# An adaLN attention and feed-forward layer on eight cores: the row maxima are subtracted by four 32-row-group products a batch, the softmax sums are formed by four 32-column groups of one bank

## The chip, the cores and the metric

One Trainium2 chip, all eight cores. Each core computes one of the eight batch elements on its own; nothing is exchanged between cores. The metric is device time in microseconds of the slowest core, for one execution of the whole layer. TensorE can run at two clock levels, 1.2 and 2.4 GHz; the profile gives the share that was granted.

## What is computed

For a batch element x of 1024 tokens by 256 features, in float32 (the top-k indices of the reference don't reach the output):

```python
m = layernorm(x) * (1 + ca) + sa                   # sa, ca, ga, sb, cb, gb = silu(c) @ wmod
h = layernorm(m) * ln_scale + ln_bias
q, k, v = (h @ w_down_q.T) @ w_up_q.T, (h @ w_down_kv.T) @ w_up_k.T, (h @ w_down_kv.T) @ w_up_v.T   # 16 heads of 64
q, k = rope(q), rope(k)
attn = softmax(q @ k.T / 8)                        # 1024 x 1024 for each head
x = x + ga * ((attn @ v) @ w_out.T + m)
h = layernorm(x) * (1 + cb) + sb
x = x + gb * (gelu(h @ W1'.T + b1) @ W2'.T + b2)   # W1', W2': weights plus a token-dependent term
```

## The kernel before

The time goes mostly into attention. The heads are taken in eight pairs, and a pair is a **step** p (0 to 7). The two heads of a pair lie on partitions 0 to 63 and 64 to 127. A step has 16 **units** i: 512 queries (a half) against 128 keys. Two units are a **batch** (0 to 7), and a batch has four **slots**, so a step has 32, and the slot number is 4 times the batch plus the place in it. In slots 0 and 1 of a batch `scores(i)` forms the transposed scores of a unit for both heads, in slot 3 `values(i)` adds the exponentials of the two units of the batch before, times v, into bank O. Lists of (slot, what, n) (`STEP` for steps 1 to 6, `FIRST` for step 0, `LAST` for step 7) place the other work of TensorE behind the slot's own, and give VectorE its order.

- **scores(i)** (L671, L676): three products of q and k, split in a high and a low part (fp32r), for each head. One head is a product over 64 rows, so the two heads make a pair on two 64-row groups of the array. Then one more pair per unit, L676, adds the negative row maxima of the queries: `spread`, which holds ones in a few rows of each 64, times `mrows`, whose first row of each 64 holds the head's negative maxima and the rest zeros. So each unit ends in two banks with scores less the maxima.
- **max1, max2** (L482): q_high times k_high, a pair, into two banks of M, of which VectorE takes the maxima (L1140, then L1144 over the parts). They belong to this step (max2, slots 1, 3, 5, 7, 8, 9) or the next (max1). **rows1** (slot 30) and **rows2** (slot 10) transpose the maxima into a bank of T (L489); ScalarE copies them to `top` (L797) and issues the two DMAs to `mrows` (L800).
- **rope** (slots 2, 6, 10, 14, L438): six full-array products of 512 columns into two banks of M, for q and k of the next step. VectorE turns them (L1121 to L1125), ScalarE takes the high part (L764), VectorE the low one, `low()` (L1133).
- **sum** (slots 2 and 6, L496): the sums of the exponentials of the step before. GpSimdE has added the exponentials of a half up in `acc` (L1018), and ones times `acc` sums over the partitions: two products of 64 columns for a half, in one bank of T. ScalarE copies the bank to `sums` (L807), SyncE's `finish` spreads a row of it by DMA over the partitions of `cs`, VectorE inverts (L1148), two more DMAs bring the inverse to `rb`, and VectorE multiplies (L1153, `normalise`).
- **v** (L465): in step 0 two of the 16 pieces of v, slots 18 and 22, in banks of T. In step 7 there is no rope and no max1, but **column** (slot 19, L506), which forms the sums of the last step's first half out of `acc`, **inverse** (22, L517), **out** (23, L529) and **turn** (31, L540).

Two rings of PSUM banks tie the engines together. **M** has three banks (maxima, rope, and the tail), freed by VectorE. **T** has four (scores, rows, sum, v, turn), freed by ScalarE: a unit of T waits until the unit four places before it has been taken. ScalarE turns each score bank into exponentials `Pt` (L870, ring of eight), in the order of T, and does in between the copies named above and, behind the third exponential of batch 6, `neighbours()` (L753), four small copies of weights for the step after the next. The step-independent tail after the loop is the output projection and the feed-forward layer.

## Time and profile before

| | us |
|---|---|
| median of three runs | 516.93 (515.29 to 517.12) |
| the profiled execution | 513.47 |
| its span, slowest core (core 5) | 511.6 |
| spans of the eight cores | 507.5 to 511.6 |
| granted TensorE clock, mean of a core | 0.976 to 0.987 |
| busy: TensorE, weight loads, VectorE, ScalarE, GpSimdE | 489.1, 303.3, 331.8, 242.2, 337.4 |

Of the span, about 63 us are setup (modulation, layer norms, down projections), 368 us are the eight steps, and some 80 us the tail. In rows of the timeline the shape "64*128 64x512" is a product over 64 rows with 128 weight columns, "128*64" one over 128 rows with 64 columns, and "x2" the number of records in a row. A float32 product has two records, an fp32r product one.

### The profile page before, as it was taken

To read this page: it belongs to the slowest core of one execution; us is meant where nothing else is said; L and a number is where in the kernel's file an instruction comes from. 1 tells how busy PE (TensorE), PEld (TensorE's weight loads), DVE (VectorE), ACT (ScalarE), POOL (GpSimd) and SP (SyncE) were. 2 spreads that over 40 slices of the span, in tenths; PEclk is the share of its full clock that TensorE was granted. 3 is DMA by queue.
4 is the path that set the end of the run, shared out by engine and by line. 5 is a ranking of instruction groups with operands and counts; after the bars stand their busy time and mean duration, and the time that the engine had idled before them with its cause. 6 is when DMAs were issued, how large, how long until landed. Compare 5 with 4: busy or idle time off the path is not lost.

```text
span 511.6 us, 7889 instructions; the slowest of 8 cores (507.5 to 511.6 us)
## 1 busy us (share of the span) xinstructions
PE 489.1 (96%) x2848; PEld 303.3 (59%) x2848; DVE 331.8 (65%) x597; ACT 242.2 (47%) x480; POOL 337.4 (66%) x273
## 2 busy tenths in 40 slices
PE   4899989999999999999999999999999899899997
PEld 4676455455555545555554555555454575789997
DVE  3678877567766876776787677678765114957342
ACT  1264454554455455445545544554545315466360
POOL 2249455795887789688878978977798837402100
PEclk8599989999999999999999999999999999999999
DMA  7600200001410010120001011000102100000001
GB/s 208 187 2 0 104 1 2 1 2 42 141 79 35 16 45 2 44 53 2 31 17 49 0 43 42 2 32 17 39 2 83 44 1 0 1 1 1 22 22 41
DMA packets 12326, 18.58 MB, mean 36 GB/s; under 512 B 5504, under 2 KB 9088, under 8 KB 11776
## 3 DMA queue, kind: packets, MB, share of 16 engines
q1 hardware_dynamic: 11344, 16.44, 10.7%
q10 hardware_dynamic: 944, 1.64, 1.0%
q8 instruction: 23, 0.38, 0.3%
q14 instruction: 15, 0.12, 0.1%
HBM read 12.66 MB, written 1.11 MB: 27 GB/s over the span
## 4 chain that ended last, share of the span: by engine, by line
PE 85%; DVE 7%; DMA 3%; ACT 2%; issue 2%; POOL 0%; ACTq 0%
PE O L706 22%; PE T L671 16%; PE M L438 10%; PE M L482 7%; PE T L676 5%; PE M L529 5%; PE M L555 5%; DVE mxp L1140 4%; PE T L555 3%; PE T L496 3%; DMA VS<-in_w_mod 2%; PE T L465 2%; PE M L412 1%; PE O L587 1%; ACT Pt L870 1%
## 5 line engine op out<-in xcount | busy, mean ns | idle before, releaser
L1018 POOL TENSOR_TENSOR acc<-acc,Pt 128x512 f32<-128x512 f32 x192 | 244.9, 1297 | 56.2 <-ACT Pt L870 46.4
L1140 DVE TENSOR_REDUCE mxp<-M 128x1 f32<-128x512 f32 x256 | 162.2, 685 | 75.1 <-PE M L482 74.8
L870 ACT ACTIVATE Pt<-T 128x512 f32<-128x512 f32 x256 | 134.8, 602 | 107.7 <-PE T L676 106.7
L706 PE MATMUL O<-Pt,Vp 128*64 128x512 f32 x512 | 123.2, 602 | 0.0
L706 PEld LDWEIGHTS O<-Pt,Vp 128*64 128x64 f32 x512 | 32.3, 136 | 59.1 <-issue 50.5
L482 PE MATMUL M<-k_high,q_high 64*128 64x512 f32 x256 | 62.1, 445 | 1.4 <-DVE k_low L1133 1.4
L1018 POOL TENSOR_TENSOR acc<-Pt 128x512 f32<-128x512 f32 x32 | 46.1, 1462 | 17.7 <-ACT Pt L870 17.7
L482 PEld LDWEIGHTS M<-k_high,q_high 64*128 64x128 f32 x256 | 30.5, 184 | 45.7 <-issue 20.4
L671 PE MATMUL T<-q_high,k_high 64*128 64x512 f32 x256 | 55.3, 410 | 0.0
L676 PE MATMUL T<-mrows,spread 64*128 64x512 f32 x256 | 53.2, 393 | 0.9 <-DMA mrows<-top 0.9
L671 PE MATMUL T<-q_high,k_low 64*128 64x512 f32 x256 | 53.1, 394 | 0.0
L671 PE MATMUL T<-q_low,k_high 64*128 64x512 f32 x256 | 53.1, 394 | 0.0
L941 POOL TENSOR_TENSOR rstd<-ve,neg_half 128x4 f32<-128x4 f32 (+1 forms) x8 | 9.2, 1147 | 61.8 <-DVE ve L1054 61.8
L671 PEld LDWEIGHTS T<-q_high,k_high 64*128 64x128 f32 x256 | 24.9, 186 | 16.6 <-issue 7.2
L676 PEld LDWEIGHTS T<-mrows,spread 64*128 64x128 f32 x256 | 26.6, 186 | 6.2 <-DMA mrows<-top 1.3
L671 PEld LDWEIGHTS T<-q_high,k_low 64*128 64x128 f32 x256 | 26.5, 186 | 4.8
L671 PEld LDWEIGHTS T<-q_low,k_high 64*128 64x128 f32 x256 | 26.5, 186 | 3.9
L529 PE MATMUL M<-wo,VS 128*128 128x256 f32 x128 | 28.6, 381 | 0.0
L529 PEld LDWEIGHTS M<-wo,VS 128*128 128x128 f32 x128 | 24.1, 190 | 5.6 <-issue 2.6
L912 ACT ACTIVATE hid<-T,b_t 128x256 f32<-128x256 f32 x32 | 13.3, 465 | 20.4 <-PE T L555 20.4
L764 ACT ACTIVATE q_high<-M 128x512 fp32r<-128x512 f32 x14 | 8.4, 598 | 25.8 <-DVE M L1125 25.8
L1125 DVE TENSOR_TENSOR M<-M,swapped 128x512 f32<-128x512 f32 x28 | 19.6, 699 | 1.0
(172 smaller groups left out, 727.7 us busy)
## 6 DMA issues: line engine op xcount, KB each, us to landing
Vp<-VS SPq DMA_DIRECT2D x8, 512.0 KB, 3.1
rb<-inverse_sums SPq DMA_DIRECT2D x14, 256.0 KB, 4.1
w_sb<-in_w SPq DMA_DIRECT2D x2, 1024.0 KB, 8.8
xt<-in_x SPq DMA_DIRECT2D x2, 512.0 KB, 8.8
VS<-in_w_mod ACTq DMA_DIRECT2D x1, 1024.0 KB, 15.9
wp<-in_w_pair SPq DMA_DIRECT2D x8, 128.0 KB, 3.9
cos_sin<-in_rope SPq DMA_DIRECT2D x1, 1024.0 KB, 13.0
wo<-in_w_out SPq DMA_DIRECT2D x1, 1024.0 KB, 4.7
```

What stands on the lines that cost most here:

```text
L438: mm = pe.matmul(bank[:, :], weights(w, kind), (c_h, c_l)[m][:, kind, cols], start=(i == 0), stop=(i == len(PASSES) - 1))
L482: pe.matmul(bank[:, :], q_high[p % 2][head(h), t * P:(t + 1) * P], k_high[p % 2][head(h), half * HALF:(half + 1) * HALF], start=True, stop ...
L496: mm = pe.matmul(bank[DH * h:DH * h + DH, :], ones[:, 0:DH], acc[:, p % 2, h, half * HALF:(half + 1) * HALF], start=True, stop=True)
L529: mm = pe.matmul(bank[:, t * D:(t + 1) * D], VS[:, f, (TPQ * q + t) * P:(TPQ * q + t + 1) * P], wo[:, f, :], start=(f == 0), stop=(f == NP ...
L555: mm = pe.matmul(bank[:, cols], of(weights[w], k), of(moving[m], k), start=(k == 0 and i == 0), stop=(k == n - 1 and i == len(PASSES) - 1))
L671: pe.matmul(banks[h][:, :], keys[head(h), kk], queries[head(h), q], start=(n == 0), stop=False)
L676: pe.matmul(banks[h][:, :], spread[head(h), :], mrows[head(h), q], start=False, stop=True)\
L706: mm = pe.matmul(OB[DH * h:DH * h + DH, :], Vp[u][:, k, DH * h:DH * h + DH], Pt[:, (2 * i + h) % P_RING, :], start=(k == 0), stop=(k == NT ...
L870: act.activation(Pt[:, j % P_RING, :], bank[:, :], ACT.Exp, scale=SCALE).then_inc(t_used, 1)
L1018: added = pool.tensor_tensor(sl, Pt[:, (j - 2 + h) % P_RING, :] if k == 1 else sl, Pt[:, (j + h) % P_RING, :], ALU.add)
L1125: dve.tensor_tensor(bank[:, :], bank[:, :], swapped[:, kind, cols], ALU.add).then_inc(m_used, 1)
L1140: dve.tensor_reduce(mxp[:, part, at, m % 2:m % 2 + 1], filled("max", p, n, h)[:, :], AX.X, ALU.max)\
```

## The change

The subtraction of the maxima leaves `scores`. A new `less_maxima(batch)` does it in slot 2, once for the four banks of a batch, ahead of the slot's listed work: four products over 32 rows each (`QUAD`), one for each 32-row group of the array. For this the row DMAs write each head's maxima to two rows of `mrows` (0 and 64 for head 0, 32 and 96 for head 1), and `spread` has ones in each group of 32. The sums of both halves and heads are formed in slot 6 in one bank, four products of 32 columns each, and slot 2 has none; `sums` is half as wide, and four DMAs instead of two bring it to `cs`. In the list of max1 the slot 28 is gone and 20 is new.

```diff
@@ -19,6 +19,7 @@
 S, D = 1024, 256
 H, DH = 16, 64
 R = 128
+QUAD = 32
 HID = 1024
 P = 128
 NP = H // 2
...
@@ -53,23 +54,23 @@
 
 MAX2 = [(slot, "max2", n) for n, slot in enumerate((1, 3, 5, 7, 8, 9), EARLY)]
-MAX1 = [(slot, "max1", n) for n, slot in enumerate((13, 15, 17, 21, 23, 25, 27, 28, 29, 31))]
-SUM = [(2, "sum", 0), (6, "sum", 1)]
+MAX1 = [(slot, "max1", n) for n, slot in enumerate((13, 15, 17, 20, 21, 23, 25, 27, 29, 31))]
+SUM = [(6, "sum", 0)]
 ROPE = [(slot, "rope", n) for n, slot in enumerate((2, 6, 10, 14))]
 LOW, INVERT, NORMALISE = ([(None, what, n) for n in range(count)]
                           for what, count in (("low", 4), ("invert", 1), ("normalise", 1)))
 ROWS1, ROWS2 = [(30, "rows1", 0)], [(10, "rows2", 1)]
-STEP = MAX2[:1] + ROPE[:1] + SUM[:1] + LOW[:1] + MAX2[1:3] + ROPE[1:2] + SUM[1:] + LOW[1:2] + MAX2[3:] + INVERT + \
+STEP = MAX2[:1] + ROPE[:1] + LOW[:1] + MAX2[1:3] + ROPE[1:2] + SUM + LOW[1:2] + MAX2[3:] + INVERT + \
        ROPE[2:3] + ROWS2 + LOW[2:3] + MAX1[:1] + ROPE[3:] + LOW[3:] + MAX1[1:3] + NORMALISE + MAX1[3:9] + ROWS1 + MAX1[9:]
 OWN = [(slot, "max2", n) for n, slot in enumerate((0, 1, 3, 4, 5, 7, 8, 9), MAXIMA // 2)]
 FIRST = OWN[:2] + ROPE[:1] + LOW[:1] + OWN[2:5] + ROPE[1:2] + LOW[1:2] + OWN[5:] + ROPE[2:3] + ROWS2 + LOW[2:3] + \
-        MAX1[:1] + ROPE[3:] + LOW[3:] + MAX1[1:3] + [(18, "v", V_LATE)] + MAX1[3:4] + [(22, "v", V_LATE + 1)] + \
-        MAX1[4:9] + ROWS1 + MAX1[9:]
+        MAX1[:1] + ROPE[3:] + LOW[3:] + MAX1[1:3] + [(18, "v", V_LATE)] + MAX1[3:5] + [(22, "v", V_LATE + 1)] + \
+        MAX1[5:9] + ROWS1 + MAX1[9:]
 
 OWN_LAST = [(slot, "max2", n) for n, slot in enumerate((0, 1, 3, 4, 5, 7), EARLY)]
-LAST = OWN_LAST[:2] + SUM[:1] + OWN_LAST[2:5] + SUM[1:] + OWN_LAST[5:] + \
+LAST = OWN_LAST[:5] + SUM + OWN_LAST[5:] + \
        [(None, "invert", 0), (10, "rows2", 1), (None, "normalise", 0), (19, "column", 0), (22, "inverse", 0),
         (23, "out", 0), (None, "norm", 0), (31, "turn", 0), (None, "spread", 0)]
...
@@ -338,9 +339,11 @@
             def finish(p):
-                sp.wait_ge(t_used, T_AT["sum", p, 1] + 1)
-                for h in range(2):
-                    sp.dma_start(cs[:, h, :], sums[DH * h:DH * h + 1, :]).then_inc(cs_in, 16)
+                sp.wait_ge(t_used, T_AT["sum", p, 0] + 1)
+                for part in range(4):
+                    half, h = part // 2, part % 2
+                    sp.dma_start(cs[DH * half:DH * half + DH, h, :], sums[QUAD * part:QUAD * part + 1, :])\
+                        .then_inc(cs_in, 16)
                 sp.wait_ge(inv_done, p + 1)
                 for h in range(2):
                     sp.dma_start(inv_d[h, :].rearrange("(p j) -> p j", p=P), rc[:, h, :]).then_inc(inv_out, 16)
...
@@ -488,12 +491,13 @@
                 pe.wait_ge(max_done, 2 * p + half + 1)
                 pe.transpose(bank[0:NT, 0:P], mx[:, half, :], ident[:, :]).then_inc(t_ready, 1)
-            def sum_rows(p, half):
-
-                bank = t_bank("sum", p, half)
-                pe.wait_ge(add_done, ADDS * p + (half + 1) * ADDS // 2)
-                for h in range(2):
-                    mm = pe.matmul(bank[DH * h:DH * h + DH, :], ones[:, 0:DH],
+            def sum_rows(p):
+
+                bank = t_bank("sum", p, 0)
+                pe.wait_ge(add_done, ADDS * (p + 1))
+                for part in range(4):
+                    half, h = part // 2, part % 2
+                    mm = pe.matmul(bank[QUAD * part:QUAD * (part + 1), :], ones[:, 0:QUAD],
                                    acc[:, p % 2, h, half * HALF:(half + 1) * HALF], start=True, stop=True)
                 mm.then_inc(t_ready, 1)
...
@@ -669,15 +673,21 @@
                     for n, (keys, queries) in enumerate(terms):
                         for h in range(2):
                             pe.matmul(banks[h][:, :], keys[head(h), kk], queries[head(h), q], start=(n == 0), stop=False)
-                    if k == 0:
+
+                def less_maxima(batch):
+
+                    half = 2 * batch // NT
+                    if 2 * batch % NT == 0:
                         pe.wait_ge(rows_in, 32 * (2 * p + half + 1))
-                    for h in range(2):
-                        pe.matmul(banks[h][:, :], spread[head(h), :], mrows[head(h), q], start=False, stop=True)\
-                            .then_inc(t_ready, 1)
+                    for part in range(4):
+                        bank = TB[T_AT["score", p, 4 * batch + part] % T_RING]
+                        rows = slice(QUAD * part, QUAD * (part + 1))
+                        pe.matmul(bank[:, :], spread[rows, :], mrows[rows, half * HALF:(half + 1) * HALF],
+                                  start=False, stop=True).then_inc(t_ready, 1)
                 if p == 0:
-                    pe.wait_ge(const_set, 6)
+                    pe.wait_ge(const_set, 8)
                     pe.wait_ge(first_lo, 1)
                     pe.wait_ge(late_lo, 1)
                 else:
...
@@ -686,6 +696,8 @@
                     for slot in range(4):
                         if slot < 2:
                             scores(2 * batch + slot)
+                        elif slot == 2:
+                            less_maxima(batch)
                         elif slot == 3 and (p or batch):
                             for i in range(2 * batch - 2, 2 * batch):
...
@@ -796,15 +808,15 @@
                     act.wait_ge(rows_in, 32 * (2 * p + half - 1))
                 act.activation(top[:, half, :], bank[0:NT, 0:P], ACT.Copy, scale=-1.0).then_inc(t_used, 1)
                 act.wait_ge(t_used, T_AT["rows", p, half] + 1)
-                for h in range(2):
-                    act.dma_start(mrows[DH * h:DH * h + 1, half * HALF:(half + 1) * HALF].bitcast(f32),
-                                  top[TPH * h:TPH * (h + 1), half, :].bitcast(f32)).then_inc(rows_in, 16)
-
-            def take_sum(p, half):
+                for unit in range(2):
+                    act.dma_start(mrows[DH * unit:DH * (unit + 1):QUAD, half * HALF:(half + 1) * HALF].bitcast(f32),
+                                  top[:, half, :].bitcast(f32)).then_inc(rows_in, 16)
+
+            def take_sum(p):
                 if p:
-                    act.wait_ge(cs_in, 32 * p)
-                act.activation(sums[:, half * HALF:(half + 1) * HALF], filled("sum", p, half)[:, :], ACT.Copy)\
+                    act.wait_ge(cs_in, 64 * p)
+                act.activation(sums[:, :], filled("sum", p, 0)[:, :], ACT.Copy)\
                     .then_inc(t_used, 1)
             act.wait_ge(low_in, 16 * LOW)
...
@@ -947,9 +959,9 @@
                 pool.tensor_tensor(sl, sl, mod_rows[:, 4:5, :].broadcast_to([P, TPQ, D]), ALU.add).then_inc(biased, 1)
             pool.wait_ge(const_set, 4)
-            for h in range(2):
-                pool.memset(spread[DH * h:DH * h + NT, :].bitcast(f32), 1.0).then_inc(const_set, 1)
-            pool.wait_ge(const_set, 6)
+            for part in range(4):
+                pool.memset(spread[QUAD * part:QUAD * part + NT, :].bitcast(f32), 1.0).then_inc(const_set, 1)
+            pool.wait_ge(const_set, 8)
             def split(full, high, low, done, count):
 
```

Left out are the places that pass the new arguments on, GpSimdE's and VectorE's waits, which follow the new numbering (`T_AT["sum", p - 2, 0]`, `cs_in` at 64 a step), and where `sums` lies in memory.

TensorE in batch 5 of step 0, which holds the second v unit; before, from the first unit's scores (`k_high, q_high` into M are the maxima of slot 21):

```order
L671 MATMUL T<-q_low,k_high 128x512 x2
L671 MATMUL T<-q_high,k_low 128x512 x2
L676 MATMUL T<-mrows,spread 128x512 x2
L671 MATMUL T<-q_high,k_high 128x512 [waits t_used]
L671 MATMUL T<-q_high,k_high 128x512
L671 MATMUL T<-q_low,k_high 128x512 x2
L671 MATMUL T<-q_high,k_low 128x512 x2
L676 MATMUL T<-mrows,spread 128x512 x2
L482 MATMUL M<-k_high,q_high 128x512 [waits m_used] x2
L465 MATMUL T<-wv_h,c_h 128x512 [waits t_used]
```

and in the changed kernel:

```order
L675 MATMUL T<-q_low,k_high 128x512 x2
L675 MATMUL T<-q_high,k_low 128x512 x2
L485 MATMUL M<-k_high,q_high 128x512 [waits m_used] x2
L675 MATMUL T<-q_high,k_high 128x512 [waits t_used]
L675 MATMUL T<-q_high,k_high 128x512
L675 MATMUL T<-q_low,k_high 128x512 x2
L675 MATMUL T<-q_high,k_low 128x512 x2
L485 MATMUL M<-k_high,q_high 128x512 [waits m_used] x2
L686 MATMUL T<-mrows,spread 128x512 x4
L468 MATMUL T<-wv_h,c_h 128x512 [waits t_used]
```

The two subtractions of a pair became one of four, it stands directly ahead of the v unit, and a second pair of maxima (slot 20) stands between the units.

TensorE in batch 1 of step 7, from the maxima of slot 5 to the values; before:

```order
L676 MATMUL T<-mrows,spread 128x512 x2
L482 MATMUL M<-k_high,q_high 128x512 [waits m_used] x2
L496 MATMUL T<-acc,ones 64x512 [waits add_done,t_used]
L496 MATMUL T<-acc,ones 64x512
L706 MATMUL O<-Pt,Vp 64x512 [waits v_in1,o_used,t_used]
```

and in the changed kernel:

```order
L485 MATMUL M<-k_high,q_high 128x512 [waits m_used] x2
L686 MATMUL T<-mrows,spread 128x512 x4
L500 MATMUL T<-acc,ones 32x512 [waits add_done,t_used]
L500 MATMUL T<-acc,ones 32x512 x3
L718 MATMUL O<-Pt,Vp 64x512 [waits v_in1,o_used,t_used]
```

The sums wait for the exponential of the batch's first score bank (`t_used`), which now becomes ready directly ahead of them. The batch before, batch 0, has no sums any more.

## Rows read from the trace of the kernel before

**Rows 1.** The page: busy time by engine, and the chain that ended last by engine.

```profile
PE 489.1 (96%) x2848; PEld 303.3 (59%) x2848; DVE 331.8 (65%) x597; ACT 242.2 (47%) x480; POOL 337.4 (66%) x273
...
PE 85%; DVE 7%; DMA 3%; ACT 2%; issue 2%; POOL 0%; ACTq 0%
```

**Rows 2.** Timeline of TensorE (start us, length us, what), batch 5 of a plain step.

```profile
230.79 1.94 PE L706 MATMUL O<-Pt,Vp 128*64 128x512 f32 x8
232.65 0.50 PE L671 MATMUL T<-q_high,k_high 64*128 64x512 f32 x2
232.99 0.40 PE L671 MATMUL T<-q_low,k_high 64*128 64x512 f32 x2
...
233.45 0.40 PE L676 MATMUL T<-mrows,spread 64*128 64x512 f32 x2
...
234.60 0.40 PE L482 MATMUL M<-k_high,q_high 64*128 64x512 f32 x2
234.93 1.94 PE L706 MATMUL O<-Pt,Vp 128*64 128x512 f32 x8
```

**Rows 3.** The same view, end of batch 1 and batch 2 of that step.

```profile
213.00 1.08 PE L496 MATMUL T<-acc,ones 128*64 128x512 f32 x4
213.90 1.89 PE L706 MATMUL O<-Pt,Vp 128*64 128x512 f32 x8
215.72 0.51 PE L482 MATMUL M<-k_high,q_high 64*128 64x512 f32 x2
...
218.12 0.57 PE L482 MATMUL M<-k_high,q_high 64*128 64x512 f32 x2
218.79 0.51 PE L438 MATMUL M<-c_h,near_h 128*128 128x512 f32 x1
```

**Rows 4.** Timeline of ScalarE, batch 6 to the next step's batch 0.

```profile
238.25 1.58 ACT L870 ACTIVATE Pt<-T 128x512 f32<-128x512 f32 x3 [2.31 <-PE T L676]
...
240.55 0.60 ACT L870 ACTIVATE Pt<-T 128x512 f32<-128x512 f32 x1
...
245.14 1.20 ACTq L800 DMA_DIRECT2D mrows<-top  x2
...
248.06 2.07 ACT L870 ACTIVATE Pt<-T 128x512 f32<-128x512 f32 x4 [2.95 <-PE T L676]
```

**Rows 5.** Timeline of VectorE, batch 2 and batch 7.

```profile
216.25 3.68 DVE L1140 TENSOR_REDUCE mxp<-M 128x1 f32<-128x512 f32 x6 [0.26 <-PE M L482]
...
244.22 0.17 DVE L1144 TENSOR_REDUCE mx<-mxp 128x8 f32<-128x16 f32 x1
```

**Rows 6.** Timeline of TensorE, from rows1 of one step to rows1 of the next, and on.

```profile
199.71 0.27 PE L489 MATMUL T<-ident,mx 128*8 128x128 f32 x1 [0.40 <-ACT Pt L870]
...
243.60 0.54 PE L482 MATMUL M<-k_high,q_high 64*128 64x512 f32 x2
244.53 0.27 PE L489 MATMUL T<-ident,mx 128*8 128x128 f32 x1 [0.40 <-ACT Pt L870]
...
247.64 0.39 PE L676 MATMUL T<-mrows,spread 64*128 64x512 f32 x2
```

**Rows 7.** Timeline of TensorE in step 0, first subtraction and second v unit.

```profile
65.17 0.50 PE L676 MATMUL T<-mrows,spread 64*128 64x512 f32 x2 [0.86 <-DMA mrows<-top]
...
99.26 0.41 PE L482 MATMUL M<-k_high,q_high 64*128 64x512 f32 x2
99.59 0.50 PE L465 MATMUL T<-wv_h,c_h 128*128 128x512 f32 x1
```

**Rows 8.** Timeline of TensorE in step 7, values of batches 0 and 1, and column.

```profile
384.88 1.89 PE L706 MATMUL O<-Pt,Vp 128*64 128x512 f32 x8
...
390.50 1.89 PE L706 MATMUL O<-Pt,Vp 128*64 128x512 f32 x8
...
406.13 1.92 PE L506 MATMUL M<-ones,acc 128*128 128x1 f32 x16 [1.57 <-POOL acc L1018]
```

**Rows 9.** Timeline of GpSimdE in step 7.

```profile
394.45 11.54 POOL L1018 TENSOR_TENSOR acc<-acc,Pt 128x512 f32<-128x512 f32 x8 [0.44 <-ACT Pt L870]
```

More of the change, by code:

```diff
@@ L273, in build @@
         obuf, cos_sin = shared([("obuf", [P, QUARTERS, TPQ, D], f32)], [("cos_sin", [P, 2, S], f32)])
-        h3_l, sums = shared([("h3_l", [P, 2, KD, QT], f32r)], [("sums", [P, S], f32)])
+        sums, h3_l = shared([("sums", [P, HALF], f32)], [("h3_l", [P, 2, KD, QT], f32r)])
         h3_h, Vp0 = shared([("h3_h", [P, 2, KD, QT], f32r)], [("Vp0", [P, NT, P], f32)])
@@ L638, in work @@
                     elif what == "sum":
-                        sum_rows(p - 1, n)
+                        sum_rows(p - 1)
                     elif what == "column":
@@ L877, in _ @@
                             elif what == "sum":
-                                take_sum(p - 1, n)
+                                take_sum(p - 1)
                             else:
@@ L1011, in _ @@
                     elif p > 1:
-                        pool.wait_ge(t_ready, T_AT["sum", p - 2, 1] + 1)
+                        pool.wait_ge(t_ready, T_AT["sum", p - 2, 0] + 1)
                     for h in range(2):
@@ L1146, in invert @@
             def invert(p):
-                dve.wait_ge(cs_in, 32 * (p + 1))
+                dve.wait_ge(cs_in, 64 * (p + 1))
                 dve.reciprocal(rc[:, :, :], cs[:, :, :]).then_inc(inv_done, 1)
```

## Prediction, before the changed kernel was run

> **What bounds the kernel now.** The page first: TensorE is busy for 96% of the span and carries 85% of the chain of work that ended last [rows 1]. Then TensorE's timeline: from the row transpose that ends one plain step to the next one is 244.53 - 199.71 = 44.8 us [rows 6], nearly all dense matmuls. So a gain must come out of TensorE's stream, and a wait put into that stream costs its full length.
>
> The prices are distances between starts. A pair of K=64 products takes (233.45 - 232.99)/2 = 0.23 us, a slot. The first pair behind a values group takes 0.34 (232.65 to 232.99), the last pair ahead of one 0.33 (234.60 to 234.93) [rows 2]. A values group behind sums of the same column form takes 215.72 - 213.90 = 1.82 with the change out of it, and behind 64-row work 232.65 - 230.79 = 1.86 [rows 2, 3]. I read this as 0.10 for each change of form until the array takes it, plus a first weight load that nothing hides: 0.11 for 128 columns, 0.05 for 64.
>
> **Maxima: 64 batches (8 steps of 8).** Removed: two pairs, 0.46. Added: one group of four. The two products of a pair, loads and all, share one slot [rows 2]; if four do likewise, 0.23. But the group has a form of its own, between the 64-row pairs and the values or the rope: one more change, 0.10 + 0.11. Net 0.46 - 0.23 - 0.21 = 0.02 gained a batch. No row shows a 32-row product. The bounds are 0.23 gained (the change is free, as from one pair to another) and 0.21 lost (four products take two slots, the change is paid). I take 0.02, nearest to the rows in which every change of form is paid.
>
> A rule that speaks against this edit stands in the Trainium skill, TensorEngine Tiling (Array Packing), Key Properties: changing the tiling mode drains TensorE. By that rule, the 0.33 and 0.34 of [rows 2] agree. The skill's TensorE: Matmul & The Clock Gate, Part 3, gives 3.07x for four row tiles; an estimate from that page is 0.30 for the group instead of 0.23, over the kernel 4 us more.
>
> **Sums: 7 steps.** Before, two products of 64 columns take 213.90 - 213.00 = 0.90, twice a step [rows 3]. Now four of 32 columns stand in one group. Batch 0 loses the 0.90, and its values have their 64-column load exposed again: 0.86 gained (rounded up). In batch 1 the group is followed by a change, 0.15. Net 0.71 a step if four column groups run as two do; if they need two turns, 0.90 less. The wait for the adds stands where the second half's stood, and nothing waits there. The four DMAs of SyncE in place of two (0.6 each, as the two of 1.20 in [rows 4]) feed a reciprocal behind reductions that end at 219.93, 6.0 after the sums [rows 3, 5]: no cost in a plain step.
>
> **What the moved subtraction does to the waits.** All four banks of T are ready at once, later in the batch. ScalarE's exponentials begin 248.06 - 247.64 = 0.42 behind a pair that is ready, take 0.60, and follow each other by 0.49 (2.07 for four) [rows 4, 6]. Behind the group, whose load is exposed, I take 0.55 from its start M, so that the first ends at M + 1.15 and its bank is TensorE's at M + 1.25. The next batch's scores come at M + 0.44 + 1.87 at the earliest, those of its second unit 0.7 later, and need the fourth exponential at M + 2.7: covered. But a unit of T directly behind the group waits until M + 1.25 against M + 0.44: 0.8 lost. Behind the rope's six products (six slots and their changes, 1.7) it is covered. This leaves three places.
>
> Step 0 has two v units there, in batches 4 and 5. Today they start without a wait, 0.33 behind the maxima (99.26 to 99.59) [rows 7]. +1.6.
>
> Step 7 has no rope: its sums in batch 1 wait 0.8, and its max rows in batch 2 too.
>
> Batch 7 of all steps but the last: rows1 now starts 244.53 - 243.60 = 0.93 behind the last maxima, held by VectorE's reduction that ends at 244.39, though the trace names ScalarE [rows 5, 6]. With the reduction earlier the exponential holds it: 0.33 + 1.25 = 1.58 behind the last maxima, +0.65. Ahead of it two pairs (0.46) and one maxima (0.23) are gone, and neighbours(), which keeps the fourth exponential of batch 6 till 240.55, makes the second scores wait 0.2 [rows 4]. +0.16. The rows' DMA, issued at 245.14 and used by 247.64, is issued 1 us later and needed 1 us later: free [rows 4, 6].
>
> **The ring M of three banks.** The maxima of slots 7, 8, 9 run at VectorE's pace: the first reduction 0.53 behind its product, six in 3.68 [rows 3, 5]. Today 215.72 to 218.79 is 3.07, the last product held by the fourth reduction (216.25 + 4 x 3.68/6 = 218.70, and 0.09 until TensorE starts). Without the subtractions in between TensorE comes to slots 8 and 9 earlier, waits 0.2 and 0.3, and issues the group and its change only then, exposed: 3.24. Batch 2 loses 0.18. Slot 28 has moved to 20, and batch 5 holds 20 and 21 with one unit of scores between them: 0.23 for the pair, and 0.3 since the second bank of slot 21 waits for the first reduction (0.53 + 0.61 + 0.09 = 1.23 against 0.92). Batch 5: +0.53. In batch 1 the rope's low part of batch 0, no longer ahead by a sum's time, holds the maxima: +0.1.
>
> **The sum.** A step of 1 to 6: batch 0 -0.88, batch 1 +0.13 + 0.1, batch 2 +0.18, batches 3, 4 and 6 -0.06, batch 5 +0.53, batch 7 +0.16. That is +0.16, six times +1.0. Step 0: at its start -1.1 (the wait of 0.86 for the rows' DMA, at 65.17, falls away and VectorE starts earlier [rows 7]), batch 2 +0.18, v units +1.6, batch 5 +0.53, batch 7 +0.16, the rest -0.07: +1.3. Step 7: batch 0 -0.6; batch 1, 390.50 - 384.88 = 5.62 today, about 6.9, +1.3 (the sums' wait 0.8, two maxima at VectorE's pace and the changes the rest); batch 2 +0.9. It reaches the end: GpSimdE's eight adds from 394.45 start with batch 2's first exponential, and column_sums at 406.13 stands idle 1.57 for them [rows 8, 9]. So +1.6, and nothing behind it. Together +3.9. The profiled execution took 513.47 (its span 511.6, the rest around it), 0.7% under the median of the runs shown, 516.93. The same work comes on top of either: 516.93 + 3.9 = 520.8.
>
> **Rivals.**
> A, the forecast, 50%: the change of form eats the maxima's slot, the waits eat the sums' gain. Its many terms of 0.1 to 0.3 are good to +-4 us together: 517 to 525.
>
> B, the other side, faster, 22%: going from 64-row to 32-row tiles costs nothing or half, since the array's rows are only divided further. For: one 64-row pair follows another with no loss. Against: all other changes are paid. It decides from 0.06 a batch, 3.9/64. At half price 64 x 0.10 = 6.4 less, 514.4; for nothing 64 x 0.20 = 12.8 less, 508.0.
>
> C, four products don't run as one slot, 15%. For: in a pair two loads of 128 columns already go at once, and four no row shows. Then 64 x 0.23 = 14.7 more, 535.5; with the sums 7 x 0.90 = 6.3 more, 542.
>
> D, the waits are partly absorbed, 13%: a wait on TensorE lets VectorE and GpSimdE catch up, which shortens a later one. Batch 5's and 7's waits have such neighbours, the v units' not. 1 to 4 us less than A: 517 to 520.
>
> **How the numbers follow.** About 0.5% (2.6 us) is what a measurement of this kernel tells from no change. A is slower by more in two of three cases: 0.34 slower, 0.16 same. B: 0.18 faster, 0.04 same. C: 0.15 slower. D: 0.11 same, 0.02 slower. Sums: faster 0.18, same 0.31, slower 0.51. The range goes from B's full gain nearly to C's maxima alone, 508 to 534; A's own is 517 to 525.
>
> **What would show it.** Right: in batch 3 or 4 four products whose starts lie within 0.03, 0.33 behind the last pair and 0.44 ahead of the values; about 4.4 from values to values with two maxima; rows1, step 0's v units and step 7's sums 1.25 behind M; sums of 0.9 once a step; VectorE's and GpSimdE's busy times and the granted clock as before. Wrong: 0.23 ahead of the group (B); a group of 0.46 or more (C); no wait ahead of slots 9 and 21 (D).

## The result, and the profile after

| | before | changed |
|---|---|---|
| median of 21 runs each, same chip, us | 520.61 | 522.55 |
| profiled execution, us | 513.47 | 524.37 |
| its span, slowest core | 511.6 (core 5) | 522.6 (core 4) |

The ratio is 1.0073, 95% interval 1.0044 to 1.0102: slower by 0.7%. In some executions the cores of one die are granted a lower clock and take some per cent longer; the ratio and the mean spans below leave those out, the medians of the table do not, and so they lie only 0.4% apart. Times are in us below as well. The runs scatter by several us, and the slowest core's span alone misleads. Core spans of the profiled execution after:

```profile
core 4: 522.6 us, clock 0.970
core 5: 508.5 us, clock 0.982
```

Core 4 began its first scores at 69.14, core 5 before at 63.34. The setup is nearly the same code, yet it took 59 to 70 on single cores of the kernels here, in no order that I can see. So I compare batches: distances between starts of values groups in TensorE's timeline, as the median over the eight cores. A stage is the sum of its batches' medians. In steps 1 to 6 these repeat from kernel to kernel to about 0.03 where the code is the same. Where a whole stays in doubt I add the mean span of the cores whose granted clock was at least 0.965: 510.6 for the kernel before, 514.4 for the changed one.

| stage | forecast of the difference | before | changed | difference |
|---|---|---|---|---|
| step 0 | +1.3 | 46.99 | 49.13 | +2.1 |
| steps 1 to 6 | +1.0 | 268.91 | 267.54 | -1.4 |
| step 7 | +1.6 | 47.11 | 49.77 | +2.7 |
| tail, from the last values | 0 | 81.83 | 81.85 | 0 |
| sum | +3.9 | | | +3.4 |

And the batches of a plain step (mean of steps 1 to 5, median of cores; a batch runs from the values of the batch before to its own):

| batch | before | changed | difference | forecast |
|---|---|---|---|---|
| 0 | 7.03 | 5.94 | -1.09 | -0.88 |
| 1 | 6.98 | 7.00 | +0.02 | +0.23 |
| 2 | 6.59 | 6.91 | +0.32 | +0.18 |
| 3 | 5.89 | 5.71 | -0.18 | -0.02 |
| 4 | 4.39 | 4.41 | +0.02 | -0.02 |
| 5 | 4.15 | 4.71 | +0.56 | +0.53 |
| 6 | 4.36 | 4.34 | -0.02 | -0.02 |
| 7 | 5.44 | 5.63 | +0.19 | +0.16 |

The page of after, busy times and chain, against [rows 1]:

```profile
PE 492.0 (94%) x2848; PEld 294.0 (56%) x2848; DVE 337.1 (65%) x597; ACT 233.3 (45%) x473; POOL 332.3 (64%) x275
...
PE 88%; DMA 3%; DVE 3%; ACT 3%; issue 1%; ACTq 1%; POOL 0%; DVEq 0%
```

TensorE is nearly as full as before and still most of the chain; the page doesn't show the change. Its timeline does (core 4), first batches 6 and 7 of step 2:

```profile
202.29 0.40 PE L485 MATMUL M<-k_high,q_high 64*128 64x512 f32 x2
202.62 0.51 PE L686 MATMUL T<-mrows,spread 32*128 32x512 f32 x4
203.06 1.94 PE L718 MATMUL O<-Pt,Vp 128*64 128x512 f32 x8
...
206.96 0.41 PE L485 MATMUL M<-k_high,q_high 64*128 64x512 f32 x2
207.30 0.50 PE L686 MATMUL T<-mrows,spread 32*128 32x512 f32 x4
208.48 0.27 PE L492 MATMUL T<-ident,mx 128*8 128x128 f32 x1 [0.68 <-ACT Pt L882]
```

The group of four starts 0.33 behind the last pair and the values 0.44 behind the group. One change of form (of rows and columns of the array that a product takes) gives 0.33, as in [rows 2]; the group's 0.44 is a slot of 0.23 and 0.21, its own open load of 0.11 and the next change of 0.10. So four 32-row products share one slot, and the change from 64 rows to 32 is paid in full. In row L492 the row transpose starts 1.18 behind the group's start: the wait for the exponential, 0.07 shorter than the 1.25 I took.

Batches 1 and 2 of step 3, against [rows 3]:

```profile
220.62 1.06 PE L500 MATMUL T<-acc,ones 128*32 128x512 f32 x8
221.62 1.94 PE L718 MATMUL O<-Pt,Vp 128*64 128x512 f32 x8
223.48 0.50 PE L485 MATMUL M<-k_high,q_high 64*128 64x512 f32 x2
...
225.63 0.81 PE L485 MATMUL M<-k_high,q_high 64*128 64x512 f32 x2
226.38 0.51 PE L686 MATMUL T<-mrows,spread 32*128 32x512 f32 x4
226.81 0.50 PE L441 MATMUL M<-c_h,near_h 128*128 128x512 f32 x1
```

The four sums of 32 columns (eight records) take 1.00 with their change of form, 0.90 without, the time of the former two. VectorE's reductions hold the maxima: from the first of them to the rope it is 226.81 - 223.48 = 3.33, forecast 3.24, before 3.07.

Step 0, batches 4 and 5, and step 7, batches 1 and 2 (before: [rows 7, 8]):

```profile
100.96 0.50 PE L686 MATMUL T<-mrows,spread 32*128 32x512 f32 x4
102.14 0.50 PE L468 MATMUL T<-wv_h,c_h 128*128 128x512 f32 x1 [0.67 <-ACT Pt L882]
...
107.29 0.51 PE L686 MATMUL T<-mrows,spread 32*128 32x512 f32 x4
108.47 0.50 PE L468 MATMUL T<-wv_h,c_h 128*128 128x512 f32 x1 [0.68 <-ACT Pt L882]
...
396.94 0.51 PE L686 MATMUL T<-mrows,spread 32*128 32x512 f32 x4
398.13 1.07 PE L500 MATMUL T<-acc,ones 128*32 128x512 f32 x8 [0.68 <-ACT Pt L882]
...
402.81 0.51 PE L686 MATMUL T<-mrows,spread 32*128 32x512 f32 x4
404.00 0.27 PE L492 MATMUL T<-ident,mx 128*8 128x128 f32 x1 [0.68 <-ACT Pt L882]
```

All four units of T that stand directly behind a group start 1.18 or 1.19 behind it, held by the exponential. Batches 0 to 4 of step 7 changed by -0.46, +1.33, +0.79, 0 and -0.04, in all +1.6, the whole forecast. The rest of step 7 is batch 5, where column stands: 8.81 before, 9.90 after, but 7.3 to 11.3 and 7.4 to 11.5 on single cores.

### The profile page after: what moved, and what is told of

It is laid out like the page before. It is cut to its first block, busy times and chain, and to the rows that moved or that the text cites. A ratio compares the mean times of both kernels' runs of the same rounds, so it can differ in the third digit from the quotient of the medians.

```text
span 522.6 us, 7885 instructions; the slowest of 8 cores (508.5 to 522.6 us)
## 1 busy us (share of the span) xinstructions
PE 492.0 (94%) x2848; PEld 294.0 (56%) x2848; DVE 337.1 (65%) x597; ACT 233.3 (45%) x473; POOL 332.3 (64%) x275
## 3 DMA queue, kind: packets, MB, share of 16 engines
HBM read 12.66 MB, written 1.11 MB: 26 GB/s over the span
## 4 chain that ended last, share of the span: by engine, by line
PE 88%; DMA 3%; DVE 3%; ACT 3%; issue 1%; ACTq 1%; POOL 0%; DVEq 0%
PE O L718 22%; PE T L675 18%; PE M L441 10%; PE M L485 9%; PE T L686 6%; PE M L533 5%; PE M L559 4%; DMA VS<-in_w_mod 3%; PE T L559 3%; PE T L468 2%; ACT Pt L882 1%; PE T L500 1%; PE O L591 1%; DVE D_sb L1202 1%; PE M L510 1%
## 5 line engine op out<-in xcount | busy, mean ns | idle before, releaser
L882 ACT ACTIVATE Pt<-T 128x512 f32<-128x512 f32 x256 | 132.9, 602 | 170.8 <-PE T L686 170.8
L718 PE MATMUL O<-Pt,Vp 128*64 128x512 f32 x512 | 125.0, 609 | 0.0
L485 PE MATMUL M<-k_high,q_high 64*128 64x512 f32 x256 | 68.4, 448 | 1.7 <-DVE k_low L1145 1.6
L485 PEld LDWEIGHTS M<-k_high,q_high 64*128 64x128 f32 x256 | 31.9, 184 | 51.8 <-issue 27.5
L675 PE MATMUL T<-q_high,k_high 64*128 64x512 f32 x256 | 56.5, 419 | 1.1 <-ACT VS L768 0.8
L1030 POOL TENSOR_TENSOR acc<-Pt 128x512 f32<-128x512 f32 x32 | 42.0, 1334 | 19.0 <-ACT Pt L882 19.0
L686 PE MATMUL T<-mrows,spread 32*128 32x512 f32 x256 | 33.0, 504 | 0.0
L686 PEld LDWEIGHTS T<-mrows,spread 32*128 32x128 f32 x256 | 12.4, 184 | 19.9 <-issue 17.8
L1133 DVE TENSOR_TENSOR swapped<-M,cos_sin 128x512 f32<-128x512 f32 x28 | 19.0, 678 | 2.8 <-PE M L441 1.4
```

The source lines that it names most:

```text
L485: pe.matmul(bank[:, :], q_high[p % 2][head(h), t * P:(t + 1) * P], k_high[p % 2][head(h), half * HALF:(half + 1) * HALF], start=True, stop ...
L675: pe.matmul(banks[h][:, :], keys[head(h), kk], queries[head(h), q], start=(n == 0), stop=False)
L686: pe.matmul(bank[:, :], spread[rows, :], mrows[rows, half * HALF:(half + 1) * HALF], start=False, stop=True).then_inc(t_ready, 1)
L718: mm = pe.matmul(OB[DH * h:DH * h + DH, :], Vp[u][:, k, DH * h:DH * h + DH], Pt[:, (2 * i + h) % P_RING, :], start=(k == 0), stop=(k == NT ...
L882: act.activation(Pt[:, j % P_RING, :], bank[:, :], ACT.Exp, scale=SCALE).then_inc(t_used, 1)
L1030: added = pool.tensor_tensor(sl, Pt[:, (j - 2 + h) % P_RING, :] if k == 1 else sl, Pt[:, (j + h) % P_RING, :], ALU.add)
```

## Experiments

Each ratio is to the kernel before, run on the same chip. The theory under test: a group saves a slot and pays a change of form; the waits for T and M take what the sums give.

**The sums alone.** Subtraction in pairs and the slots of max1 as before, sums as changed.

```diff
-                elif slot == 2: less_maxima(batch)          # back in scores(i), two pairs
-MAX1 = ... enumerate((13, 15, 17, 20, 21, 23, 25, 27, 29, 31))
+MAX1 = ... enumerate((13, 15, 17, 21, 23, 25, 27, 28, 29, 31))
```

> The sums' part of the change alone: four 32-column groups in one bank in slot 6, none in slot 2; the subtraction, its place and the list of maxima are those of the kernel before. My theory: the sums save 0.90 in batch 0 less 0.05, and cost about 0.13 in batch 1 for one more change of the array's form, so a step of 1 to 6 goes from 44.82 to about 44.1, step 7 gains as much in its batches 0 and 1, and the kernel is about 5 us faster (1%). Rival: the gain in the changed kernel's batch 0 (1.08) came mostly from the subtraction's group, then batch 0 gains under 0.5 here and the kernel under 3 us.

Measured: 510.71, ratio 0.986 (0.979 to 0.994). Batch 0 fell by 0.91, which excludes the rival. A plain step takes 44.07 instead of 44.83; step 7 44.88, 7.25 of it in batch 5. Over steps 1 to 6 the sums are worth 0.72 a step, priced at 0.71, and the rest of the change costs what they bring and more: the mean span is 504.2 here and 514.4 with both.

**Pairs in the place of the group.** The changed kernel with two 64-row pairs in `less_maxima`, of the same four banks.

```diff
-    pe.matmul(bank[:, :], spread[rows, :], mrows[rows, ...])                       # 32 rows
+    pe.matmul(bank[:, :], spread[head(part % 2), :], mrows[head(part % 2), ...])   # 64 rows
```

> The changed kernel, but the subtraction in slot 2 is made by two pairs of 64-row products (the layout of rows and ones is that of the kernel before), so it stands in the same place with the same waits, takes two slots instead of one, and has no form of its own. My theory, a change of form costs what the slot saves: pairs of 0.46 in place of a group of 0.23 with its change of 0.20, a step of 1 to 6 within 0.3 of the changed kernel's 44.65, the kernel within 2 us of it. Rival, the form is free and the moved place alone costs: 0.23 a batch more than the changed kernel, a step about 46.4, the kernel about 14 us slower than it.

Measured: 513.91 in one run, which says little of the whole. Batches 1, 2, 3, 4 and 6 take 7.03, 6.93, 5.74, 4.44 and 4.36 against 7.00, 6.91, 5.71, 4.41 and 4.34 with the group: 0.02 to 0.03 between them, as a change of form (0.21) that costs nearly a slot (0.23) gives. The rival's 0.23 a batch is not there. Where ScalarE is waited for, the pairs do better, since the first two banks are ready a slot earlier: batch 7 5.18 against 5.63, step 0's v batches 5.79 and 5.96 against 6.05 and 6.34. A step is 44.38, with the group 44.64. From the trace, batch 1 of this kernel (core 3):

```profile
208.90 0.46 PE L485 MATMUL M<-k_high,q_high 64*128 64x512 f32 x2
209.12 0.71 PE L685 MATMUL T<-mrows,spread 64*128 64x512 f32 x4
209.76 0.51 PE L441 MATMUL M<-c_h,near_h 128*128 128x512 f32 x1
```

There is no gap ahead of the four products here (0.22), and two slots and a change, 0.64, behind their start: 0.86 in all. With the group it is 0.41 + 0.43 = 0.84 in the same place (218.18, 218.59, 219.02), where 0.08 of the 0.41 is a wait for VectorE. In batch 6, where nothing waits ahead of the values, it is 0.22 + 0.55 with the pairs and 0.33 + 0.44 with the group: level.

**The units of T behind the values.** The changed kernel; v, and step 7's sums and max rows, one slot later.

```diff
-[(18, "v", V_LATE)] ... [(22, "v", V_LATE + 1)]      LAST: (6, "sum", 0) ... (10, "rows2", 1)
+[(19, "v", V_LATE)] ... [(23, "v", V_LATE + 1)]      LAST: (7, "sum", 0) ... (11, "rows2", 1)
```

> The changed kernel with its four uncovered units of T moved one slot back, behind the values: the v units of step 0 to slots 19 and 23, the sums of step 7 to slot 7 and its rows2 to slot 11. My theory, each waits 0.8 for the first exponential behind the group: batch 4 and 5 of step 0 fall by 0.8 each, batches 1 and 2 of step 7 too, 3.2 us together, and the kernel is within 1.5 us of the one before. Rival: the wait only moves on to the next scores, since their banks of T come free later; then under 1 us is gained.

Measured: 520.77, ratio 1.0049 (1.0009 to 1.0088). Step 0 became 1.6 shorter, as expected. Batches 1 to 3 of step 7 became 1.5 shorter together, but batch 5 went from 9.90 to 11.70, and step 7 took 50.08. The whole is not told apart from the changed kernel's: the intervals overlap. Core 5, TensorE and then GpSimdE:

```profile
407.69 1.94 PE L718 MATMUL O<-Pt,Vp 128*64 128x512 f32 x8
412.25 3.00 PE L510 MATMUL M<-ones,acc 128*128 128x1 f32 x16 [2.62 <-POOL acc L1030]
415.18 0.80 PE L675 MATMUL T<-q_high,k_high 64*128 64x512 f32 x2
415.77 0.63 PE L675 MATMUL T<-q_low,k_high 64*128 64x512 f32 x2
416.20 0.63 PE L675 MATMUL T<-q_high,k_low 64*128 64x512 f32 x2
```

```profile
395.34 16.76 POOL L1030 TENSOR_TENSOR acc<-acc,Pt 128x512 f32<-128x512 f32 x12 [1.69 <-ACT Pt L882]
```

GpSimdE's twelve adds now run without a gap and end at 412.10: TensorE comes earlier and waits for them, 2.62. Behind column the pairs stand 0.43 apart (415.77 to 416.20) instead of 0.23. Two stretches of that core, from the values to column and from column to the inverse (length; busy time and records of PE, PEld, DVE, ACT and POOL; granted clock, DMA share and GB/s):

```profile
407.69:412.25 4.56, 1.94 (x13) 0.52 (x9) 2.05 (x1) 2.56 (x5) 4.42 (x4) 1.00 0.01 2
412.25:418.77 6.52, 6.52 (x32) 5.04 (x33) 0.21 (x1) 0.00 (x0) 2.30 (x2) 0.55 0.01 3
```

A clock of 0.55 is near the lower of the two levels (0.5). In step 7 the gain turned into a new wait, with slow products behind it.

**The same, and column two slots later** (`(19, "column", 0)` to `(21, "column", 0)`).

> The changed kernel with the v units of step 0, the sums and the rows2 of step 7 behind the values of their batches (slots 19, 23, 7, 11), and column in slot 21 instead of 19. With the first alone step 0 gained 1.6 and batches 1 to 3 of step 7 gained 1.5, but batch 5 of step 7 took 11.70 against 9.90, and the whole came to 1.0049. Theory (the 1.5 gained in step 7 came out ahead of GpSimdE's last adds and turned into the wait of column for them, with a lower clock after it): with column two slots later batch 5 takes about 7.2, step 7 about 45.6 instead of 50.1, step 0 stays at 47.5; steps 1 to 6 as in the changed kernel, 267.5; ratio to before 0.994 to 0.998. Rival (batch 5 is long for another reason, the clock phase or the adds of the sums): batch 5 stays over 9.5 and the ratio at 1.003 to 1.006.

Measured: batch 5 of step 7 8.36, step 7 47.20, step 0 47.69, steps 1 to 6 267.6. The theory holds in the stages, the size doesn't: 2.9 gained in step 7, not 4.5. (Taken as one distance, step 7 has a median of 47.8 here and 50.3 in the experiment above, 2.5 gained.) TensorE still waits about 1.0 for the adds (TensorE of core 6), and batch 6 took 11.41 instead of 10.94.

```profile
401.26 0.39 PE L675 MATMUL T<-q_high,k_low 64*128 64x512 f32 x2
402.68 1.92 PE L510 MATMUL M<-ones,acc 128*128 128x1 f32 x16 [1.03 <-POOL acc L1030]
```

The whole was 524.64 (six runs, 519.16 to 532.15), ratio 1.0108 (1.0013 to 1.0203), where 0.994 to 0.998 was expected. The mean span of the cores with a clock of at least 0.965 was 510.2, with the kernel before 510.6 and with the experiment above 513.6, which agrees with the stages; what the whole takes stays open.

**Maxima earlier in the kernel before** (max2 slots 1 and 5 to 0 and 4, max1 slot 13 to 12), since the changed kernel showed two batches shorter than forecast.

> The kernel before, with the maxima ahead of three ropes moved one unit of scores earlier (slots 1, 5, 13 to 0, 4, 12), nothing else. The changed kernel was faster in batches 0 and 3 than I had it, by 0.15 to 0.2. My theory: in the kernel before the rope's second product waits for VectorE's reduction of these maxima, some 0.15 a rope (0.27 and 0.34 in place of 0.23 and 0.23), and the shorter way from maxima to rope was lengthened by the change. Then each of these batches falls by 0.15, a step by 0.4, the kernel by 2.5 to 3 us. Rival: the rope's wait is for something else (its weights, or the ring's other bank) and stays; the step stays at 44.8.

Measured: 515.54, ratio 0.9927 (0.9877 to 0.9976). Batch 3 went from 5.89 to 5.73, the changed kernel's 5.71. In the kernel before the rope's fourth product waits for a bank that VectorE is still reducing, and its weight load then stands open again:

```profile
204.84 0.40 PE L438 MATMUL M<-c_h,near_l 128*128 128x512 f32 x1
205.12 0.50 PE L438 MATMUL M<-c_h,wp_h 128*128 128x512 f32 x1
205.45 0.39 PE L438 MATMUL M<-c_l,wp_h 128*128 128x512 f32 x1
```

0.28 and 0.33 instead of 0.23 and 0.23, 0.15 too much. In the changed kernel the group stands between the maxima and the rope, the bank is free in time (there the same three products start 0.23 and 0.23 to 0.24 apart), and the batches gain it. As medians over steps 1 to 5 and the eight cores the two distances are 0.27 to 0.28 and 0.33 in batches 0, 1 and 3 of the kernel before, and 0.23 and 0.23 to 0.24 in the changed kernel and in this one. With the maxima earlier, batch 0 hardly shortened (7.00 instead of 7.03), and neither did batch 1 (6.95 instead of 6.98), though the wait is gone there too; batch 0 of step 3, core 3:

```profile
200.50 0.51 PE L676 MATMUL T<-mrows,spread 64*128 64x512 f32 x2
200.95 0.51 PE L438 MATMUL M<-c_h,near_h 128*128 128x512 f32 x1
...
201.75 0.39 PE L438 MATMUL M<-c_h,wp_h 128*128 128x512 f32 x1
201.98 0.39 PE L438 MATMUL M<-c_l,wp_h 128*128 128x512 f32 x1
```

The fourth and fifth product stand 0.23 apart, but the first one now comes 0.45 behind the last pair instead of 0.32. From the maxima of slot 0 on, the rows of the pairs are 0.51 long instead of 0.40. I read this as the second product of those maxima waiting for a bank, since they stand close behind the maxima of slot 31; no run tests it. Steps 1 to 6 gained 1.3; batch 5 of step 7 came 1.5 shorter too, which differs between cores for reasons of its own (below).

**Slot 28 instead of 20 in the changed kernel.**

> The changed kernel with the one maxima pair moved back from slot 20 to slot 28. My theory: batch 5 of a plain step falls by 0.56, from 4.70 to the kernel before's 4.14, and batch 7 grows by 0.23 for the pair and 0.3 for the wait on the first reduction, from 5.63 to about 6.15, since both now lie ahead of the group; a step stays within 0.1 of 44.65. Rival: rows1 waits for VectorE again, whose last reduction of that half is then later than the exponential, and batch 7 grows by 0.8 or more.

Measured: 522.69, one run. Batch 5 4.12, batch 7 6.15, a step 44.58 against 44.64. The moved maxima cost 0.59 in batch 5 and spare 0.52 in batch 7. With the group the move is neutral in a plain step.

**Slot 20 alone in the kernel before.**

> The kernel before with the one maxima pair moved from slot 28 to slot 20 and nothing else. My theory: batch 5 goes from 4.14 to 4.45 (the pair's 0.23 and 0.1 of waiting, as here a whole unit of 0.92 lies between the two), batch 7 from 5.44 to 4.6, a step from 44.83 to 44.3. So the new list is a gain by itself, and a loss only where the subtraction stands behind it. Rival: batch 7 keeps its wait, 5.2, and a step stays at 44.9.

Measured: 516.7, one run. Batch 5 4.50 and batch 7 4.60, as expected, but batch 0 7.47 instead of 7.03, and a step 44.73 instead of 44.83. Once rows1 is earlier, the next step's first subtraction is too, and it waits for the row DMA, which nobody had waited for in a plain step.

**A mix: sums as changed, slot 20 in place of 28 and 12 in place of 13, subtraction in pairs after each unit.**

> The sums' part of the change and the subtraction of the kernel before, with the new list of maxima (20 in place of 28) and slot 12 in place of 13. My theory, from the stages: the sums give 0.72 a plain step, slot 12 gives 0.16 in batch 3, batch 5 loses 0.3, and batch 7 gains 0.23 for the pair and 0.6 for rows1, which then waits neither for VectorE's reduction nor for an exponential. A step of about 43.4, the kernel about 9 us faster than before (ratio 0.982). Rival: rows1 stays held by the exponential that stands four places before it, then batch 7 stays at 5.2 and a step at 44.0, ratio 0.987.

Measured: 510.38, ratio 0.9895 (0.9855 to 0.9934). A step is 43.86; I expected 43.4. Batch 7 4.60, batch 0 6.57 instead of 6.12: the same wait. TensorE of core 0, then ScalarE:

```profile
242.92 0.27 PE L492 MATMUL T<-ident,mx 128*8 128x128 f32 x1
...
245.79 0.40 PE L675 MATMUL T<-q_high,k_low 64*128 64x512 f32 x2
246.34 0.50 PE L681 MATMUL T<-mrows,spread 64*128 64x512 f32 x2 [0.15 <-DMA mrows<-top]
```

```profile
244.07 1.20 ACTq L805 DMA_DIRECT2D mrows<-top  x2
```

The subtraction stands 0.55 behind the pair ahead of it instead of 0.23, and the pair behind it comes at 246.68, 0.34 later: 0.11 more for a load in the open.

**The mix with column two slots later.**

> The mixture of the run before, and in step 7 column_sums stands behind the scores of batch 5 (slot 21 in place of 19). In the kernel before, TensorE idles there 0.6 or 1.6 us for GpSimdE, and then runs some us at the lower clock. My theory: the scores fill the idle time, the clock stays at its higher level, and although inverse then waits 0.6 for VectorE's reciprocal, batch 5 of step 7 falls to 7 us or less in every core (it is 7.25 to 11 now). Rival: the idle time only moves to inverse, and the clock falls as often as before.

Measured: 511.98, ratio 0.9904 (0.9871 to 0.9936). The wait for GpSimdE is gone (core 1), but the inverse two units on waits for VectorE's copy of the columns:

```profile
405.16 0.40 PE L681 MATMUL T<-mrows,spread 64*128 64x512 f32 x2
405.49 1.95 PE L510 MATMUL M<-ones,acc 128*128 128x1 f32 x16
407.82 1.11 PE L521 MATMUL M<-ident,columns 128*64 128x128 f32 x16 [0.39 <-DVE columns L1163]
```

Batch 5 takes 7.15 on seven of eight cores where it was 7.25 to 8.84. As a mean over cores it fell by 1.0 and batch 6 rose by 0.55. The whole doesn't show the remaining 0.4; the mean spans are 503.5 and 503.6.

**The last mix with one row DMA instead of two.**

```diff
-                for h in range(2):
-                    act.dma_start(mrows[DH * h:DH * h + 1, half ...], top[TPH * h:TPH * (h + 1), half, :])
+                act.dma_start(mrows[0:P:DH, half ...], top[:, half, :])       # waits on rows_in: 16 a half
```

> The last mix (sums of four 32-column groups, subtraction in pairs after each unit as before, max1 in slot 20 in place of 28, column in slot 21), but the two DMAs that bring a half's negative maxima to mrows are one: it takes the eight rows of top and writes partitions 0 and 64. In the mix the first subtraction of batch 0 waited for the second of the two DMAs, about 0.5 us later than the pair of scores ahead of it, so that batch 0 took 6.57 instead of the 6.12 of the kernel with the sums alone. Theory (the queue of ScalarE issues the two in turn, 0.6 us each, and the second is the late one): the only DMA lands 0.6 earlier, the wait is gone, batch 0 of a plain step takes 6.12 again, a step 43.4 instead of 43.9, steps 1 to 6 together 260.7 instead of 263.4; step 7 has no such wait in batch 0 to lose (5.17). Ratio to the kernel before 0.980 to 0.985. Rival (the time is the landing of any DMA, and one with two destination partitions takes as long as two with one): batch 0 stays at 6.4 to 6.6 and a step at 43.9; ratio 0.990.

Measured: 505.35, ratio 0.977 (0.973 to 0.981), the fastest here; the mean span of its cores was 498.8, of the kernel before 510.6. Batch 0 takes 6.11, a plain step 43.44, steps 1 to 6 260.63. Step 7's batch 0 shortened too, 5.17 to 4.78, and step 0's first two batches, 13.80 to 12.76, which I had not expected: the first subtraction of all, 1.35 behind its pair in the experiment above (61.39 to 62.74 on core 2), stands 0.24 behind it here (61.88 to 62.12). ScalarE gained as well: there it issues one DMA for 1.11 where two took 1.85, ahead of its last two copies of v. TensorE of core 7 and its ScalarE:

```profile
244.09 0.27 PE L492 MATMUL T<-ident,mx 128*8 128x128 f32 x1
...
246.96 0.40 PE L675 MATMUL T<-q_high,k_low 64*128 64x512 f32 x2
247.20 0.39 PE L681 MATMUL T<-mrows,spread 64*128 64x512 f32 x2
```

```profile
245.24 0.52 ACTq L804 DMA_DIRECT2D mrows<-top  x1
```

The issue takes 0.52 instead of 1.20, and the subtraction starts 0.24 behind the pair. The rival, that any such DMA lands as late, is excluded. One DMA without the other edits was not run.

All stages together, each the sum of its batches' medians ("plain step" is step 3). Taken as one distance the median over the cores differs by more than 0.1 only in step 7 of the two kernels with the units behind the values (50.3 and 47.8) and in step 0 of "slot 28" (50.0):

| kernel | plain step | step 0 | steps 1 to 6 | step 7 | ratio |
|---|---|---|---|---|---|
| before | 44.83 | 46.99 | 268.91 | 47.11 | 1 |
| changed | 44.64 | 49.13 | 267.54 | 49.77 | 1.0073 |
| sums alone | 44.07 | 46.94 | 264.58 | 44.88 | 0.986 |
| pairs in place | 44.38 | 48.19 | 266.30 | 48.93 | one run |
| behind the values | 44.64 | 47.54 | 267.54 | 50.08 | 1.0049 |
| and column later | 44.65 | 47.69 | 267.59 | 47.20 | 1.0108 |
| maxima earlier | 44.60 | 46.71 | 267.57 | 45.60 | 0.9927 |
| slot 28 | 44.58 | 49.38 | 267.59 | 49.77 | one run |
| slot 20 alone | 44.73 | 46.43 | 268.52 | 47.54 | one run |
| mix | 43.86 | 46.31 | 263.37 | 46.78 | 0.9895 |
| mix, column later | 43.90 | 46.20 | 263.44 | 45.20 | 0.9904 |
| mix, one DMA | 43.44 | 45.20 | 260.63 | 44.78 | 0.977 |

## Why the forecast came out as it did

The sign and the size of the whole, 520.8 on 516.93 (+0.75%), agree with +0.73%. That they agree so closely is partly luck: by stages the sum missed by -2.4 in steps 1 to 6, by +0.8 in step 0 and by +1.1 in step 7, and these nearly cancel.

**What held.** The group's price held: one slot for four products, the change paid, batches 4 and 6 unchanged within 0.03 (in the changed kernel, and with the pairs in place). Rival B, no gap ahead of the group, is excluded by the 0.33, and rival C, a group of two slots, by the 0.44. The draining at a change of tiling mode (the Trainium skill, TensorEngine Tiling (Array Packing), Key Properties) agrees with the 0.33 ahead of the group; the 0.30 that I estimated for four row tiles from TensorE: Matmul & The Clock Gate, Part 3, does not, 0.44 less the change of 0.21 leaves 0.23. The sums in one group took the 0.90 forecast. The wait for T was 0.8 as priced: step 0's batch 4 grew by 0.76 and its batch 5 by as much again over the +0.53 of its maxima, and step 7's batches 1 and 2 by +1.33 and +0.79. Batch 5 of a plain step came out as forecast. So did batch 7, with two terms off against each other: the wait for the exponential was 0.07 shorter than taken, and the one for neighbours(), put at 0.2, is 0.3 (batch 7 is 0.33 shorter in step 6, which has none). The -0.6 for step 7's batch 0 stands in the prediction without its sum; it was -0.46.

**Steps 1 to 6 failed in sign**: +0.16 a step forecast, -0.2 measured, 1.4 faster instead of 1.0 slower. The term that was missing is a wait in the kernel before, the rope's fourth product behind a reduction, 0.15 each in batches 0, 1 and 3. The prediction looked at the ring M only for what the new kernel would wait for, and not for what the kernel before waited for already. The term accounts for nearly all of the misses of batches 0 and 3. In batch 1 the low part's wait is there (218.18 to 218.59, 0.41 instead of 0.33), but with the rope no longer held it nets +0.02, not +0.23; batch 2 was mis-sized the other way, +0.32 for +0.18. Step 6 adds -0.3, since its batch 7 has no neighbours().

**Step 0's start failed**: -1.1 forecast, -0.2 measured. The wait for the rows' DMA did go, but the second unit's scores now stand ahead of the subtraction, and they wait for banks of T that hold v (core 4, TensorE, then ScalarE):

```profile
69.94 0.39 PE L485 MATMUL M<-k_high,q_high 64*128 64x512 f32 x2
71.12 0.50 PE L675 MATMUL T<-q_high,k_high 64*128 64x512 f32 x2 [0.79 <-ACT VS L768]
```

```profile
69.89 1.09 ACT L768 ACTIVATE VS<-T 128x512 f32<-128x512 f32 x2 [1.78 <-PE T L468]
```

These copies of v end at 70.98, 1.84 behind the first scores. Before, they ended 1.86 behind them (65.20), just when the wait for the DMA did (65.17), and so cost nothing of their own. I had priced the stall that goes and not named what is as late.

**Step 7** was +1.6 in the batches I priced. The 1.1 more lies in batch 5, which I held for a fixed wait. It is not. With column in slot 19 TensorE waits there about 0.5 or 1.5 for GpSimdE's adds on single cores of the kernel before, and 0.7 or 1.7 in the changed one, and in every kernel the next values then come mostly 4.8, 6.3 or 7.9 behind column, the last after a stretch at a granted clock of 0.57 (core 4 of the changed kernel, 415.61 to 423.49). Which it is varies from core to core. So about 0.2 of the 1.1 is a longer wait; I can't say from eight cores that the change caused the rest.

**Rival D**, waits partly absorbed, finds no support: the waits of v and of step 7 were paid in full, batch 5 took +0.56, and the slots 8 and 9 do wait (batch 2, +0.32).

VectorE's and GpSimdE's busy times moved from 331.8 and 337.4 to 337.1 and 332.3, which I had expected unchanged. A kernel with neither edit (the early maxima) shows 337.9 and 335.8, so I take the first for a difference between executions; the second stays open.

## What to carry to other kernels

Packing smaller products into one group pays only if the slots it removes are worth more than the changes of form it adds: here 0.23 against 0.21, while every unit that shares the buffers moved from a bank ready early to four ready late. Before you put a wait's disappearance into a sum, list what stands between the old place and the new one, and what each queue behind it will now reach first; the row DMA, the copy of v and GpSimdE's adds were each next in line here. Where a first consumer waits for the second of two small DMAs of one queue, try one DMA with a strided destination: here it brought 2.8 in steps 1 to 6, the moved maxima (slots 12 and 20) 1.2 (sums alone to mix), once they had made it the limit.

## What was unexpected of the hardware

- Four products over 32 rows (K=32) of 512 columns onto four banks share a slot of 0.23, as two over 64 rows do, and four sums of 32 columns take 0.90, as two of 64 do.
- Four 32-row products instead of two 64-row pairs came out level because going from 64-row to 32-row products costs 0.33 against 0.23 and 0.11 more for the open load, though both divide the rows of the array.
- At column TensorE stood idle for 1.57 [rows 8] or 2.62 and then ran eight products of one column (16 records); behind them the granted clock was 0.55 (experiment with the units behind the values) and pairs ran 0.43 apart instead of 0.23. Behind the 0.7 waits for the exponential they kept 0.23. With no idle ahead of column (the mix with column two slots later, core 1) and 0.39 ahead of the inverse, the values group behind it still took 3.61 instead of 1.94, at a granted clock of 0.52 (408.72:412.26), so the idle time ahead of column is not the whole cause.
- One DMA of 4 KB onto two partitions was issued in 0.52, two of 2 KB in 1.20, in a plain step, and the rows arrived early enough to end the wait.
